# Gated cross-attention in split float32: the first k-step in column halves, with the gates of all four row tiles

**Profiler page.** The page is one execution under the profiler, slowest core; times in us unless marked ns, Lnnn a source line. Parts: engine busy times, 40 slices in busy tenths (PEclk is TensorE's granted clock), DMA queues, the critical chain, the costliest instruction groups (busy, mean ns, idle before and its releaser), DMA issues.

```text
span 169.9 us, 2110 instructions
## 1 busy us (share of the span) xinstructions
PE 162.8 (96%) x730; PEld 132.9 (78%) x730; DVE 96.1 (57%) x169; ACT 79.8 (47%) x167; POOL 73.9 (44%) x81
## 2 busy tenths in 40 slices
PE   7899999999999999999999999999999999999970
PEld 2577888888888888888888888888888888888960
DVE  0593475065389967412299879012299888025692
ACT  3586796376581275315560576015160573113541
POOL 0005981906296395705920598405000593003821
PEclk9999999999999999999999999999999999999997
DMA  3999907959631987464304846510004846610051
GB/s 106 294 379 430 389 11 185 277 223 418 257 122 20 286 296 206 185 194 180 123 0 108 229 159 246 186 67 0 0 0 118 233 147 247 186 61 0 2 189 62
DMA packets 14363, 28.98 MB, mean 171 GB/s; under 512 B 1424, under 2 KB 6288, under 8 KB 13968
## 3 DMA queue, kind: packets, MB, share of 16 engines
q1 hardware_dynamic: 14208, 28.71, 49.9%
q10 hardware_dynamic: 144, 0.13, 0.2%
HBM read 20.45 MB, written 8.39 MB: 170 GB/s over the span
## 4 chain that ended last, share of the span: by engine, by line
PE 93%; DMA 2%; ACT 1%; issue 1%; POOLq 0%; DVE 0%; POOL 0%; ACTq 0%
PE work L546 16%; PE work L547 16%; PE work L548 16%; PE gate L546 13%; PE gate L548 13%; PE gate L547 13%; DMA xt_raw<-x_t_dram 2%; PE work L565 1%; PE work L570 1%; PE work L575 1%; PE gate L582 1%; PE gate L586 1%; PE gate L591 1%; ACT xt_hi L383 0%; POOLq L65 0%
## 5 line engine op out<-in xcount | busy, mean ns | idle before, releaser
L321 POOL TENSOR_TENSOR rows<-v,rows 128x512 f32<-128x512 f32 x11 | 14.2, 1293 | 42.7 <-DVE v L806 42.6
L548 PE MATMUL gate<-wg_hi,xt_lo 128*128 128x512 f32 (+1 forms) x60 | 22.5, 375 | 0.0
L547 PE MATMUL gate<-wg_lo,xt_hi 128*128 128x512 f32 (+1 forms) x60 | 22.5, 375 | 0.0
L546 PE MATMUL gate<-wg_hi,xt_hi 128*128 128x512 f32 (+1 forms) x60 | 22.5, 375 | 0.0
L303 POOL TENSOR_TENSOR ctxt_lo<-ctxt_raw,ctxt_hi 128x512 fp32r<-128x512 f32 x8 | 12.7, 1608 | 20.1 <-ACT ctxt_hi L399 20.1
L756 DVE TENSOR_TENSOR ct_lo<-work,ct_hi 128x512 fp32r<-128x512 f32 x8 | 5.5, 691 | 26.4 <-ACT ct_hi L463 26.4
L422 ACT ACTIVATE z<-z 128x512 f32<-128x512 f32 (+1 forms) x17 | 10.1, 602 | 20.5 <-DVE z L798 20.5
L463 ACT ACTIVATE ct_hi<-work 128x512 fp32r<-128x512 f32 x8 | 4.8, 598 | 29.1 <-PE work L548 29.1
L303 POOL TENSOR_TENSOR ctx_lo<-ctx_raw,ctx_hi 128x512 fp32r<-128x512 f32 x8 | 10.2, 1294 | 18.4 <-ACT ctx_hi L408 18.4
L303 POOL TENSOR_TENSOR xt_lo<-xt_raw,xt_hi 128x512 fp32r<-128x512 f32 x12 | 15.5, 1330 | 4.2 <-ACT xt_hi L417 4.1
L779 DVE TENSOR_REDUCE neg_max<-work 128x1 f32<-128x512 f32 x16 | 11.0, 692 | 7.5 <-PE work L548 7.3
(11 more groups left out here) (90 smaller groups left out, 395.3 us busy)
## 6 DMA issues: line engine op xcount, KB each, us to landing
blocks<-raw_then_blocks SPq DMA_DIRECT2D x32, 128.0 KB, 2.4
raw_then_blocks<-blocks SPq DMA_DIRECT2D x8, 512.0 KB, 4.3
rows<-x_dram SPq DMA_DIRECT2D x4, 1024.0 KB, 6.5
out_dram<-rows SPq DMA_DIRECT2D x15, 256.0 KB, 2.1
xt_raw<-x_t_dram SPq DMA_DIRECT2D x3, 1024.0 KB, 7.7
ctxt_raw<-ctx_t_dram SPq DMA_DIRECT2D x4, 512.0 KB, 5.1
ctx_raw<-ctx_dram SPq DMA_DIRECT2D x4, 512.0 KB, 6.2
xt_raw<-x_t_dram SPq DMA_DIRECT2D x4, 256.0 KB, 5.4
```

What stands on the lines that cost most here:

```text
L321: nc.gpsimd.tensor_tensor(rows[:, n, cols], v[:, n % 2, cols], rows[:, n, cols], ALU.add)\
L546: nc.tensor.matmul(bank, w_hi, m_hi, start=start, stop=False)
L547: nc.tensor.matmul(bank, w_hi, m_lo, start=False, stop=False)
L548: return nc.tensor.matmul(bank, w_lo, m_hi, start=False, stop=stop)
```

**Starting point.**

| | before |
|---|---|
| device time, median of 3 | 172.48 us |
| profiled execution, own time | 171.71 us |
| its span | 169.9 us |
| mean granted TensorE clock | 0.994 |
| TensorE busy | 162.8 us (96%) |
| VectorE, ScalarE, GpSimd busy | 96.1, 79.8, 73.9 us |

**Reference program.**

```python
memory_proj = jnp.einsum('bme,de->bmd', memory, W_mem)
scores = jnp.einsum('bnd,bmd->bnm', hidden_states, memory_proj) / jnp.sqrt(jnp.float32(D))
attn = jax.nn.softmax(scores, axis=-1)
memory_context = jnp.einsum('bnm,bmd->bnd', attn, memory_proj)
gate_input = jnp.concatenate([hidden_states, memory_context], axis=-1)
gate = jax.nn.sigmoid(jnp.einsum('bnf,df->bnd', gate_input, W_gate) + b_gate)
fused = hidden_states + gate * memory_context
return _rmsnorm(fused, norm_w)
```

**Patch.** Four things are changed at the start, and three in the stage of the first softmax.

- k-step 0 is loaded, split and multiplied in two column halves of 256; ScalarE issues two of its loads. The loads of k-steps 1 to 3 are as before.
- After these halves, TensorE runs k-step 0 of the gates of row tiles 2 and 3; their later call, `gate_x(0, n)`, does k-steps 1 to 3.
- `wgm` therefore goes to the banks `work[0]` and `work[1]`, and waits until the exponentials have read them.
- The warm-up has 6 matmuls.
- VectorE divides row tile 1 of batch 0 by its sum, ahead of the maximum of tile 3.
- ScalarE issues two of the four stores of the second block pair of batch 0.
- `xw` of batch 1 waits for the remainders of `wgm`.

```diff
-        wgm_bank = [gate[2], gate[3]]
+        wgm_bank = [work[0], work[1]]
...
-        WARM_UP = 10
+        WARM_UP = 6
...
-            for k in range(KD):
+            sp.dma_start(xt_raw[:, 0, FIRST], x_t[0, :, 0, FIRST]).then_inc(xt00_loaded, 16)
+            sp.dma_start(wgt_raw[:, 0, FIRST], w_gate_t[:, 0, FIRST]).then_inc(wg10_loaded, 16)
+            sp.dma_start(wgt_raw[:, 0, SECOND], w_gate_t[:, 0, SECOND]).then_inc(wg1_loaded[0], 16)
+            for k in range(1, KD):
...
-            for h in range(TN // PAIR):
-                store_blocks(0, h)
+            store_blocks(0, 0)
+            store_blocks_of(0, 1, range(SP_GROUPS))
...
+            act.dma_start(wm_raw[:, 0, :], w_mem[:, 0, :]).then_inc(wm_loaded[0], 16)
+            act.dma_start(xt_raw[:, 0, SECOND], x_t[0, :, 0, SECOND]).then_inc(xt0_loaded[0], 16)
+            xt0_first_part(0, FIRST, xt00_loaded, xt00_hi_done)
+            wg1_first_part(0, FIRST, wg10_loaded, wg10_hi_done)
+            xt0_first_part(0, SECOND, xt0_loaded[0], xt_hi_done)
+            wg1_first_part(0, SECOND, wg1_loaded[0], wg1_hi_done)
+            for k in range(1, KD):
+                xt0_first_part(k, slice(0, N), xt0_loaded[k], xt_hi_done)
+                act.wait_ge(wm_loaded[k], 16)
+                nc.scalar.activation(wm_hi[:, k, :], wm_raw[:, k, :], ACT.Copy).then_inc(wm_hi_done, 1)
+                wg1_first_part(k, slice(0, D), wg1_loaded[k], wg1_hi_done)
...
-            for n in range(1, TN):
+            for n in range(2, TN):
                 first_normalise(n)
             wgm_first_part(0)
+            act.wait_ge(flip_done, TN)
+            for q in range(SP_GROUPS, QN):
+                act.dma_start(blocks[1, :, :, q, :].rearrange("c j r -> j c r"),
+                              flipped[q * Q:(q + 1) * Q, 1].rearrange("j c t s i -> j c (t s i)"))\
+                    .then_inc(blocks_stored[1], 16)
...
+                pe.wait_ge(wm0_hi_done, 1)
+                first_xw(0, FIRST, True, xt00_hi_done, xt00_ready, 1)
+                first_gates(0, FIRST, True, wg10_hi_done, wg10_ready, 1)
+                first_xw(0, SECOND, False, xt_hi_done, xt_ready, 1)
+                first_gates(0, SECOND, False, wg1_hi_done, wg1_ready, 1)
+                for n in range(2, TN):
+                    ns = slice(n * P, (n + 1) * P)
+                    product(gate[n][:, :], xt_hi[:, 0, 0, ns], xt_lo[:, 0, 0, ns],
+                            wg1_hi[:, 0, :], wg1_lo[:, 0, :], True, False)
+                for k in range(1, KD):
+                    pe.wait_ge(wm_hi_done, k)
+                    first_xw(k, slice(0, N), False, xt_hi_done, xt_ready, k + 1)
+                    first_gates(k, slice(0, D), False, wg1_hi_done, wg1_ready, k + 1)
...
-                    pe.wait_ge(exp_done, 2)
+                    pe.wait_ge(wgm_ready, KE)
...
-                for k in range(KD):
+                for k in range(1 if b == 0 else 0, KD):
                     last = product(gate[n][:, :], xt_hi[:, b % 2, k, ns], xt_lo[:, b % 2, k, ns],
...
             row_max(0, 2)
             inverse_sum(0, 0)
+            normalise(0, 1)
             row_max(0, 3)
-            inverse_sum(0, 1)
             inverse_sum(0, 2)
```

More of the change, by code:

```diff
@@ L53, in bass_gated_cross_attention @@
     Q, QN, PAIR = 32, P // 32, 2
+    SP_GROUPS = QN // 2
     TILES = [(n, slice(0, D)) for n in range(TN)]
@@ L57, in bass_gated_cross_attention @@
     DVE_FUSED = TN - POOL_FUSED
+    FIRST, SECOND = slice(0, N // 2), slice(N // 2, N)
     LAST_POOL_FUSED = 2
@@ L129, in bass_gated_cross_attention @@
         xt0_loaded = [sem(f"xt0_loaded{k}") for k in range(KD)]
+        xt00_loaded = sem("xt00_loaded")
+        wg10_loaded = sem("wg10_loaded")
         wg1_loaded = [sem(f"wg1_loaded{k}") for k in range(KD)]
@@ L140, in bass_gated_cross_attention @@
         wm0_hi_done = sem("wm0_hi_done")
+        xt00_hi_done = sem("xt00_hi_done")
+        xt00_ready = sem("xt00_ready")
+        wg10_hi_done = sem("wg10_hi_done")
+        wg10_ready = sem("wg10_ready")
         wm_hi_done = sem("wm_hi_done")
@@ L165, in bass_gated_cross_attention @@
         prob_ready = sem("prob_ready")
+        row1_ready = sem("row1_ready")
         pt_hi_done = sem("pt_hi_done")
@@ L224, in load_rows, with store_blocks_of @@
                 sp.dma_start(rows[:, :, :], x[b].rearrange("(t p) d -> p t d", p=P)).then_inc(x_loaded, 16)
-            def store_blocks(b, h):
+            def store_blocks_of(b, h, groups):
                 sp.wait_ge(flip_done, TN * b + PAIR * (h + 1))
@@ L229, in store_blocks @@
                     sp.wait_ge(moved_loaded[h], 16 * b)
-                for q in range(QN):
+                for q in groups:
                     sp.dma_start(blocks[h, :, :, q, :].rearrange("c j r -> j c r"),
@@ L233, in store_blocks @@
                         .then_inc(blocks_stored[h], 16)
+            def store_blocks(b, h):
+                store_blocks_of(b, h, range(QN))
             def load_moved(b, h):
@@ L379, in _, with xt0_first_part, wg1_first_part @@
         def _(act):
-            for k in range(KD):
[L382 to L388, removed]
+            def xt0_first_part(k, cols, loaded, done):
+                act.wait_ge(loaded, 16)
+                nc.scalar.activation(xt_hi[:, 0, k, cols], xt_raw[:, k, cols], ACT.Copy).then_inc(done, 1)
+            def wg1_first_part(k, cols, loaded, done):
+                act.wait_ge(loaded, 16)
+                nc.scalar.activation(wg1_hi[:, k, cols], wgt_raw[:, k, cols], ACT.Copy).then_inc(done, 1)
+            act.dma_start(wm_raw[:, 0, :], w_mem[:, 0, :]).then_inc(wm_loaded[0], 16)
[9 more added lines that the diff above has]
+                wg1_first_part(k, slice(0, D), wg1_loaded[k], wg1_hi_done)
             def wg2_first_parts():
@@ L553, in xw_part @@
                                xt_hi[:, b % 2, k, :], xt_lo[:, b % 2, k, :], k == 0, k == KD - 1)
-            def first_products():
[L557 to L592, removed]
@@ new lines, in first_xw @@
+            def first_xw(k, cols, start, x_hi, x_ready, count):
+                pe.wait_ge(x_hi, count)
+                for e in range(KE):
+                    es = slice(e * P, (e + 1) * P)
+                    nc.tensor.matmul(xw_bank[e][:, cols], wm_hi[:, k, es], xt_hi[:, 0, k, cols],
+                                     start=start, stop=False)
+                pe.wait_ge(wm_ready, k + 1)
+                for e in range(KE):
+                    es = slice(e * P, (e + 1) * P)
+                    nc.tensor.matmul(xw_bank[e][:, cols], wm_lo[:, k, es], xt_hi[:, 0, k, cols],
+                                     start=False, stop=False)
+                pe.wait_ge(x_ready, count)
+                for e in range(KE):
+                    es = slice(e * P, (e + 1) * P)
+                    last = nc.tensor.matmul(xw_bank[e][:, cols], wm_hi[:, k, es], xt_lo[:, 0, k, cols],
+                                            start=False, stop=k == KD - 1)
+                    if k == KD - 1:
+                        last.then_inc(xw_done, 1)
@@ new lines, in first_gates @@
+            def first_gates(k, cols, start, w_hi, w_ready, count):
+                pe.wait_ge(w_hi, count)
+                for n in range(2):
+                    ns = slice(n * P, (n + 1) * P)
+                    nc.tensor.matmul(gate[n][:, cols], xt_hi[:, 0, k, ns], wg1_hi[:, k, cols],
+                                     start=start, stop=False)
+                for n in range(2):
+                    ns = slice(n * P, (n + 1) * P)
+                    nc.tensor.matmul(gate[n][:, cols], xt_lo[:, 0, k, ns], wg1_hi[:, k, cols],
+                                     start=False, stop=False)
+                pe.wait_ge(w_ready, count)
+                for n in range(2):
+                    ns = slice(n * P, (n + 1) * P)
+                    nc.tensor.matmul(gate[n][:, cols], xt_hi[:, 0, k, ns], wg1_lo[:, k, cols],
+                                     start=False, stop=False)
@@ new lines, in first_products @@
+            def first_products():
+                pe.wait_ge(wm0_hi_done, 1)
[4 more added lines that the diff above has]
+                for n in range(2, TN):
+                    ns = slice(n * P, (n + 1) * P)
+                    product(gate[n][:, :], xt_hi[:, 0, 0, ns], xt_lo[:, 0, 0, ns],
[4 more added lines that the diff above has]
+                    first_gates(k, slice(0, D), False, wg1_hi_done, wg1_ready, k + 1)
@@ L607, in gate_x @@
                 ns = slice(n * P, (n + 1) * P)
-                if b == 0:
-                    pe.wait_ge(wgm_ready, n - 1)
-                else:
+                if b > 0:
                     pe.wait_ge(z_done, TN * (b - 1) + n + 1)
-                for k in range(KD):
+                for k in range(1 if b == 0 else 0, KD):
                     last = product(gate[n][:, :], xt_hi[:, b % 2, k, ns], xt_lo[:, b % 2, k, ns],
@@ L654, in gate_weights @@
                 es = slice(e * P, (e + 1) * P)
```

(27 more changed lines are left out.)

**Effect.** Change in run time: +0.87%.

| | before | after |
|---|---|---|
| device time, median of 7 runs each | 172.31 us (171.75 to 173.20) | 173.88 us (172.83 to 174.17) |
| ratio to before, 95% interval | | 1.0087 [1.0062, 1.0111] |
| profiled execution, own time | 171.71 us | 172.83 us |
| its span | 169.9 us | 171.0 us |
| mean granted TensorE clock | 0.994 | 0.991 |

The kernel became slower by 0.9%, where about 0.5% faster was forecast. The profiled execution of the kernel after is the fastest of its seven: it is 1.1 us over the profile before, where the medians are 1.57 us apart.

The account below looks back on a forecast made before the run. It took TensorE to bound the kernel. Terms -0.7 (covered waiting), -0.5 (earlier first product), +0.16 (halves) and +0.2 (split waiting) were summed to -0.85 us, with 171.6 us predicted, range 170.8 to 172.8.

Parts of the forecast that it names:

- TensorE bounds the kernel, so only its feeding counts: Whole kernel: only the time until TensorE is fed without a break, plus any new stall, can move the total.
- The moved matmuls cover 0.7 us of waiting at the second k-step: Second k-step: six matmuls of gate tiles 2 and 3 (1.36 us) cover about 0.7 us lost to loads and splits.
- First product 0.5 us earlier: Start: 256 KB for 384 KB, two queues and a half-width xt copy bring it from 5.40 to 4.9 us.
- The halves cost 0.16 us, and the small splits 0.2 us of waiting: First k-step: twelve matmuls become pairs of halves, 0.16 us; small ScalarE and VectorE split pieces add perhaps 0.2 us.
- TensorE is 0.85 us earlier: Products after the softmax: TensorE reaches them 0.85 us earlier, the sum of the forecast's gains and costs.
- No stall, or a tenth or two: Products after the softmax: split store and VectorE division free four tiles about 1 us earlier, so little or no wait.
- The way to the other side: the low clock after a short warm-up, 173.2 us: First products: after about 1.1 us idle, 3 us at low clock lose 1.5 us; slower overall had 0.15.
- slack of 0.7 us: Before the products after the softmax: pt_lo finished at 38.1 us, about 0.7 us ahead of them at 38.8.

**Why the prediction was wrong.**

The main cause: the attention product of batch 0 doesn't wait for TensorE's work but for the way round through the first softmax (scores, exponentials, transposes, block stores and loads, `pt_lo`), and that way begins with the first score. What delays the first score delays the product. Two parts of the change do so, each tried alone in the kernel before. With the six matmuls (1.36 us) put in front of the scores and no other part of the change but the banks that this needs, the first score came at 18.16 us in the profile (before 16.96), and the kernel was slower by 0.60% [0.30%, 0.91%], 1.09 us. With six warm-up matmuls and nothing else changed it came at 17.96 us, and the kernel was slower by 0.61% [0.26%, 0.96%], 1.08 us. The whole change costs 0.87% [0.62%, 1.11%].

In the profile after, which is of its fastest execution, the first score is only 0.25 us later (17.21), since the products begin 1.08 us earlier. But the way round takes 22.3 us in the place of 21.1, and the attention product starts at 39.68 in the place of 38.83. Of the 1.18 us that the way round is longer, 0.44 lie in front of the end of the transposes, where the held-up division is, and 0.74 in the block transfers, which vary by more than that in the unchanged kernel. The rest of the span is the same within 0.3 us.

The steps of the prediction:

- *TensorE bounds the kernel, so only its feeding counts.* True from the attention product on. It fails between the first score and that product: there a chain over VectorE, ScalarE, SyncE and the DMA queues runs beside TensorE, and TensorE's work was longer than it by 0.7 us in the profile that was read.
- *The moved matmuls cover 0.7 us of waiting at the second k-step.* Right. The second step starts at 9.05 us directly behind the first one, and the steps then take 2.73 and 2.71 us.
- *First product 0.5 us earlier.* It was 1.08 us earlier, 4.32 in the place of 5.40 us; how much of it the two queues gave and how much the smaller loads was not tried.
- *The halves cost 0.16 us, and the small splits 0.2 us of waiting.* The pace of the halves at the high clock is as forecast, 0.24 us for two. The waiting was mis-sized: the first four pairs took 0.43, 0.34, 0.34 and 0.34 us, 0.5 us more together, and three of the first pairs started about 0.05 us behind the end of the piece that they read.
- *TensorE is 0.85 us earlier.* Right in size: its other work was finished 1.03 us earlier, at 37.80.
- *No stall, or a tenth or two.* This is the step that failed; the stall was 1.73 us. I set the 0.85 us against a slack of 0.7 us and let the split store and the VectorE division make it up. Three things were wrong in it. First, 1.36 us are taken from the cover whatever happens at the start; the right account is that the way round begins 0.25 us later, and the product waits for it. Second, the slack of 0.7 us was one execution's: the unchanged kernel, profiled again, had a way round of 22.61 us in the place of 21.14 and a stall of 0.71 us at this very place. Its transfers took 10.79 us, in the first profile 9.35. Third, the division and the split store did not shorten the way: the division took 1.42 us, since GpSimd had begun a remainder 0.15 us ahead of it, and the transposes ended 10.28 us after the first score in the place of 9.84. With GpSimd made to wait the division took 0.49 us and the transposes ended at 9.34.
- *The way to the other side: the low clock after a short warm-up, 173.2 us.* This happens in some executions. In the kernel before with six warm-up matmuls (173.36 us), 512-column matmuls ran 0.43 us apart to about 8.6 us, and the first score came 1.0 us later; the forecast had 1.5 us for it, and a part was hidden in the wait for the second k-step. In the profile after there is no low clock behind the warm-up, and TensorE stood only 0.39 us between warm-up and first product, not 1.1. Of two more profiles with the same start, one had it to 6.9 us (first score 17.99) and one to 8.1 us (18.59). So it can't explain the profile after, and it can explain why the other executions are slower than that one; this is argued, as they weren't profiled. I had given it too small a chance.

That two causes each cost 0.6% alone and 0.9% together agrees with the gain at the start, which the whole change has and neither part has alone; it isn't shown term by term. With the move taken back, the changed kernel was still at 1.0056 [1.0029, 1.0083], which agrees with what the short warm-up alone costs. Against it stands that ten warm-up matmuls put into the changed kernel didn't help: it took 174.15 to 175.12 us. In the profiled execution of that kernel the ten held the first product back to 5.07 us, 0.75 us later than in the profile after; the rest of that loss is unexplained.

A note on the shared port stands apart from these sums. The Trainium skill ("SBUF — State Buffer", "Who interferes with whom") says that a `tensor_scalar` on VectorE in a two-port mode and a GpSimd instruction exclude each other, and that whoever issues first holds the port for the whole instruction. The traces agree: 1.42 us behind a GpSimd remainder that began first, 0.49 us ahead of it.

Open: how much the division is worth by itself. With it back on ScalarE, and the ScalarE stores kept, the kernel was at 1.0023 [0.9988, 1.0057], clearly below the whole change's 1.0087 [1.0062, 1.0111]; that alone would make the division a second main cause. But with the stores also back on SyncE it was at 1.0065 [1.0034, 1.0096], and with the stores alone back at 1.0034 [1.0005, 1.0063]. The effects don't add up. Open too is what makes the block transfers vary by 1.4 us.

**What to carry to other kernels.**

Before work is moved forward on the busy engine, ask what it was covering where it stood: a chain over other engines that used to start in front of it, and now starts behind it, is later by the moved time, less any waiting that the move fills. Once that chain is the longer way, the time that TensorE wins at the chain's end is only a longer stall. A slack of a few tenths of a microsecond read from one profile is no slack if DMA transfers are in the chain; look at a second execution. Price a shorter warm-up by the first products at half their pace (first score 1.0 us later here), and a longer one by what it holds back when the data come early (0.75 us here).

**What the runs showed of the hardware.**

- With TensorE idle for 1.5 us between six warm-up matmuls and the first product, 512-column matmuls ran 0.43 us apart (1.2 GHz) for another 3 us. With half-width ones, 0.35 to 0.55 us behind the warm-up, the low pace ended at 6.9 us in one execution and 8.1 in another, and in a third the products had the high pace from the start, with the same program up to there. The granted-clock column read 1.00 in the slow stretches all the same: the pace of the matmuls shows the low clock where the column doesn't. A gap alone doesn't: 0.34 us a pair was a wait for data. The Trainium skill ("TensorE: Matmul & The Clock Gate", "Part 1: The HAM clock gate") says that the array is throttled by default, that activity releases it, and that the point varies from run to run; the traces agree with the last: ten warm-up matmuls took 3.75 us in one execution of the unchanged kernel and 4.45 in another.
- In two executions the granted clock fell to 0.50 for about three microseconds, 0.4 and 1.5 us after TensorE had started again behind waits of 1.9 and 1.5 us (at 41 to 44 us and at 11 to 14 us). In two others it stayed at 1.00 behind waits of 1.7 and 1.8 us.
- The same VectorE instruction took 0.49 us, or 1.42 us where GpSimd had started a `tensor_tensor` 0.15 us before it.
- From the last transpose to the first copy of the last two tiles, through block stores and loads in DRAM, one unchanged program took 9.35 and 10.79 us in two executions.
